# Adapter gathers through DRAM during gate/up, and an earlier order of loads, splits and sums at two stage passages, in a four-layer LoRA kernel

### Which function is being tuned?

```python
def reference(x, ids0, ids1, ids2, ids3, ...):
    # layer 0: one 512x512 weight, 8 experts of rank 16, top 2 of a router, with a bias for the sequence's language
    x = x + einsum(x, W0) + 2 * einsum(einsum(x, A0), gates, B0)
    # layer 1: one 512x512 weight with a bias, adapter ids1[b] of 32
    x = x + einsum(x, W1) + b1 + 2 * (x @ A1[ids1]) @ B1[ids1]
    # layer 2: gate, up (512 -> 1376) and down (1376 -> 512), each with an adapter ids2[b] of 16
    gate, up = lora(x, W_gate, A_gate, B_gate), lora(x, W_up, A_up, B_up)
    x = x + lora(silu(gate) * up, W_down, A_down, B_down)
    # layer 3: an adapter ids3[b] of 64, with no weight of its own
    x = x + (x @ B3[ids3]) @ A3[ids3]
    return x
```

### What was edited?

- The down B adapters and both adapters of layer 3 are gathered into DRAM scratch, one sequence in each of the gate/up tiles 3 to 10, and read from there in large transfers. Layer 3's B adapter is read four times over the partitions and split there, instead of split first and stacked by sixteen transfers; that split is of 2,048 columns instead of 512.
- Layer 1's B adapter is written to DRAM (high and low) and stacked from there with four transfers instead of sixteen.
- The second pair of gate/up weights is issued before the gathers of layer 2's B adapters; the fourth down weight is issued before the loads of layer 3's B adapter.
- Sums and splits are reordered: `sum_w(1)` ahead of `place_agu`, `sum_w(2)` ahead of `sum_rest(0)`, `split_gs(1)`, `split_w(2)` and the splits of the rank-16 product earlier, the second down tile's split ahead of gate/up's last additions. TensorE makes the gate/up rank-16 product one block earlier, and `p6(1)` ahead of `p3(0)`.

```diff
@@ SP: loads @@
             load_wgu(0)
+            sp.wait_ge(b1_lo_done, 1)
+            sp.dma_start(b1_dram[0], b1_hi).then_inc(b1_written, 16)
+            sp.dma_start(b1_dram[1], b1_lo).then_inc(b1_written, 16)
+            load_wgu(1)
+            sp.wait_ge(b1_written, 32)
+            for q in range(4):
+                sp.dma_start(b1_stack[quad(q)].bitcast(F32),
+                             b1_dram[q // 3].rearrange("(q r) n -> r q n", q=2 * NP)).then_inc(b1_stacked, 16)
             gather_b2()                      # now without the down columns
-            sp.wait_ge(b_lo_done, 1)
-            for h in range(HALVES):
-                stack13(b1_stack, 0, h, b1_stacked[h])
-            load_wgu(1)
             load_gs(0)
             load_gs(1)
             for f in range(2, NF):
                 load_wgu(f)
                 load_gs(f)
+                if f >= 3:
+                    gather_bdn(f - 3)
+                    gather_a3(f - 3)
+                    gather_b3(f - 3)
...
             sp.wait_ge(p7_done, NF)
-            gather(sp, l3a, 2, a_cols(a_raw[1], KR), a3_in)
-            gather(sp, l3b, 2, b_rows(1), b3_in)
-            for m in range(3, NF):
-                load_dn(m)
-            sp.wait_ge(b_lo_done, 2)
+            sp.wait_ge(a3_gathered, BATCH * 16)
+            sp.dma_start(a_raw[1], a3_dram[:, :]).then_inc(a3_in, 16)
+            load_dn(3)
             sp.wait_ge(up1_part, NF)
-            for h in range(HALVES):
-                stack13(b3_stack, 1, h, b3_stacked)
-            for m in range(NF, TILES):
+            sp.wait_ge(b3_gathered, BATCH * 16)
+            for q in range(4):
+                sp.dma_start(b3_raw[quad(q)], b3_dram[:, :]).then_inc(b3_in, 16)
+            for m in range(4, TILES):
                 load_dn(m)
+            def gather_later(b, table, n, cols, dst, landed):
+                slot = sp.value_load(ids_sb[0:1, n * BATCH + b:n * BATCH + b + 1], min_val=0, max_val=table.shape[0] - 1)
+                sp.dma_start(dst, table[bass.ds(slot, 1), :, cols].rearrange("s r n -> (s r) n")).then_inc(landed, 16)
@@ TensorE @@
-                    if h == 1 and j == KD - 1:
+                    if h == 1 and j == 2:
                         pe.wait_ge(agu_placed, 1)
...
             p7(0)
             p6(0)
+            p6(1)
...
             p7(1)
-            p6(1)
             p3(1)
@@ ScalarE @@
             split_operand("B12_0")
+            stack_tgu(0)
...
             split_operand("T1_1")
-            stack_tgu(0)
...
             silu_1(0)
+            split_w(2)
             keep_s5(1)
             keep_s7(1)
             silu_0(1)
-            split_w(2)
...
                     split_dn(0)
                     split_act(0)
+                    split_dn(1)
+                    split_act(1)
                 silu_0(f)
...
-                elif m == 7:
-                    split_b13(1, b3_in)
+                elif m == 8:
+                    sc.wait_ge(b3_in, 64)
+                    hi(b3_flat, b3_raw).then_inc(b3_hi_done, 1)
@@ VectorE (the down splits as on ScalarE) @@
             split_gs(0)
+            split_gs(1)
             add_x(3, 0)
             split_operand("B12_0")
+            mask_tgu(0)
+            lo_tgu(0)
             add_x(3, 2)
...
-            mask_tgu(0)
-            lo_tgu(0)
             add_x(3, 3)
...
-            split_gs(1)
             mask_tgu(1)
...
             acts_of(0)
+            split_w(2)
             u2_of(1)
-            split_w(2)
@@ GpSimd @@
             sum_w(0)
+            sum_w(1)
             place_agu()
-            sum_w(1)
             for name in SUMS:
                 sum_x(name)
+            sum_w(2)
             sum_rest(0)
-            sum_w(2)
             sum_rest(1)
```

More of the change, by code:

```diff
@@ L123, in build @@
         adn_raw = at("adn_raw", 196, BATCH * NF * R, F32).rearrange("p (b n) -> p b n", b=BATCH)
-        b_lo = (at("b1_lo", 180, D, F32), at("b3_lo", 70, D, F32))
-        b_hi = (at("b1_hi", 182, D, F32), at("b3_hi", 116, D, F32))
+        b1_lo, b1_hi = at("b1_lo", 180, D, F32), at("b1_hi", 182, D, F32)
         b1_stack = at("b1_stack", 64, 2 * NP * D, F32R).rearrange("p (q n) -> p q n", q=2 * NP)
-        b3_stack = at("b3_stack", 56, 2 * NP * D, F32R).rearrange("p (q n) -> p q n", q=2 * NP)
+        b3_raw = at("b3_raw", 116, 2 * NP * D, F32)
+        b3_flat = at("b3_stack", 56, 2 * NP * D, F32R)
+        b3_stack = b3_flat.rearrange("p (q n) -> p q n", q=2 * NP)
         warm = at("warm", 64, HT, F32R)
@@ L174, in build @@
         bdn_dram = nc.dram_tensor("b2_down", (PR, 2 * NP * D), F32).ap()
+        b1_dram = nc.dram_tensor("b1_parts", (2, P, D), F32).ap()
+        a3_dram = nc.dram_tensor("a3_gathered", (P, BATCH * KR), F32).ap()
+        b3_dram = nc.dram_tensor("b3_gathered", (PR, 2 * NP * D), F32).ap()
         x_in = [[sem(f"x_in{h}{k}") for k in range(KD)] for h in range(HALVES)]
@@ L182, in build @@
         b2_gathered, bdn_gathered, bdn_in = sem("b2_gathered"), sem("bdn_gathered"), sem("bdn_in")
-        b1_stacked = [sem(f"b1_stacked{h}") for h in range(HALVES)]
-        b3_stacked = sem("b3_stacked")
+        b1_written, b1_stacked = sem("b1_written"), sem("b1_stacked")
+        a3_gathered, b3_gathered = sem("a3_gathered"), sem("b3_gathered")
         wgu_in = [sem(f"wgu_in{s}") for s in range(2)]
@@ L191, in build @@
             sem(n) for n in ("x0_hi", "x0_lo", "a0_hi", "a0_lo", "b0_hi", "b0_lo", "w0_hi", "w0_lo", "w1_hi", "w1_lo"))
-        b_hi_done, b_lo_done = sem("b_hi_done"), sem("b_lo_done")
+        b1_hi_done, b1_lo_done, b3_hi_done, b3_lo_done = (
+            sem(n) for n in ("b1_hi_done", "b1_lo_done", "b3_hi_done", "b3_lo_done"))
         a_cast, a1_placed, a3_placed, agu_placed, adn_cast, adn_placed = (
@@ L249, in a_cols, with b_rows @@
             return lambda b: dst[:, b * n:(b + 1) * n]
-        def b_rows(n):
-            return lambda b: b_lo[n][b * R:(b + 1) * R, :]
+        def b_rows(b):
+            return b1_lo[b * R:(b + 1) * R, :]
         def wait_t_added(eng, m):
@@ L303, in _ @@
             sp.dma_start(bias1_sb, bias1[:, :]).then_inc(bias1_in, 16)
[L305 to L310, removed]
             def gather_b2():
@@ L321, in gather_b2, with rows_of, gather_bdn, gather_a3 @@
                                      b2_gathered, 16)
-                    sp.dma_start(bdn_dram[rows, q * D:(q + 1) * D],
-                                 l2b[bass.ds(slot, 1), :, gu_cols:gu_cols + D].rearrange("s r n -> (s r) n")).then_inc(
-                                     bdn_gathered, 16)
+            def gather_later(b, table, n, cols, dst, landed):
+                slot = sp.value_load(ids_sb[0:1, n * BATCH + b:n * BATCH + b + 1], min_val=0, max_val=table.shape[0] - 1)
+                sp.dma_start(dst, table[bass.ds(slot, 1), :, cols].rearrange("s r n -> (s r) n")).then_inc(landed, 16)
+            def rows_of(b):
+                return slice(b % 2 * R, (b % 2 + 1) * R), slice(b // 2 * D, (b // 2 + 1) * D)
+            def gather_bdn(b):
+                rows, cols = rows_of(b)
+                gather_later(b, l2b, 1, slice(NF * 2 * P, NF * 2 * P + D), bdn_dram[rows, cols], bdn_gathered)
+            def gather_a3(b):
+                gather_later(b, l3a, 2, slice(0, KR), a3_dram[:, b * KR:(b + 1) * KR], a3_gathered)
+            def gather_b3(b):
+                rows, cols = rows_of(b)
+                gather_later(b, l3b, 2, slice(0, D), b3_dram[rows, cols], b3_gathered)
             def load_wgu(f):
@@ L525, in adapter1 @@
                     if o == order[0]:
-                        pe.wait_ge(b1_stacked[h], NP * 64)
+                        pe.wait_ge(b1_stacked, 64)
                         t_stacked(u)
@@ L710, in _ @@
                 elif m == NF + 4:
-                    pe.wait_ge(b3_stacked, 2 * NP * 64)
+                    pe.wait_ge(b3_lo_done, 1)
                     t_stacked(6)
@@ L802, in stack_tgu @@
                 else:
-                    for i in range(HALVES):
-                        sc.wait_ge(b1_stacked[i], NP * 64)
+                    sc.wait_ge(b1_written, 32)
                 t = tgu_stack[:, h]
@@ L810, in stack_tgu, with split_b1 @@
                     hi(t[quad(3), g, :], t_own[quad(2 * g), :]).then_inc(tgu_hi, 1)
-            def split_b13(n, landed):
-                sc.wait_ge(landed, BATCH * 16)
-                hi(b_hi[n].bitcast(F32R), b_lo[n]).then_inc(b_hi_done, 1)
+            def split_b1():
+                sc.wait_ge(b1_in, BATCH * 16)
+                hi(b1_hi.bitcast(F32R), b1_lo).then_inc(b1_hi_done, 1)
             def split_operand(name):
@@ L914, in _ @@
             gating(0)
-            split_b13(0, b1_in)
+            split_b1()
             gated(0)
@@ L969, in _ @@
                     split_act(0)
+                    split_dn(1)
+                    split_act(1)
                 silu_0(f)
                 silu_1(f)
-            split_dn(1)
-            split_act(1)
             split_dn(2)
```

(33 more changed lines are left out.)

### What does the profiler show before the change?

The page is one execution under the profiler, slowest core; times in us unless marked ns, Lnnn a source line. Parts: engine busy times, 40 slices in busy tenths (PEclk is TensorE's granted clock), DMA queues, the critical chain, the costliest instruction groups (busy, mean ns, idle before and its releaser), DMA issues.

```text
span 317.4 us, 4204 instructions
## 1 busy us (share of the span) xinstructions
PE 281.5 (89%) x1333; PEld 231.7 (73%) x1333; DVE 202.8 (64%) x287; ACT 132.2 (42%) x198; POOL 154.5 (49%) x238
## 2 busy tenths in 40 slices
PE   7999999929838898999999999999419998999993
PEld 5776878818626676888888888887318887888882
DVE  3868767366774489978787877756036428646443
ACT  4825333043292464365535553543044335533202
POOL 0244499701750295865586558454604632634300
PEclk9999999978978999999999999999958999999999
DMA  6955533834002004431343223016143353224003
GB/s 200 390 136 142 154 111 93 209 81 132 3 0 66 0 2 132 132 116 50 103 132 108 76 83 100 2 28 129 30 141 105 105 160 102 66 66 160 7 0 132
DMA packets 19151, 31.63 MB, mean 100 GB/s; under 512 B 5690, under 2 KB 7354, under 8 KB 18874
## 3 DMA queue, kind: packets, MB, share of 16 engines
q1 hardware_dynamic: 18234, 29.86, 32.1%
q0 software_dynamic: 896, 1.51, 1.9%
HBM read 27.17 MB, written 3.80 MB: 98 GB/s over the span
## 4 chain that ended last, share of the span: by engine, by line
PE 50%; SPq 22%; DVE 6%; issue 6%; POOL 6%; DMA 4%; ACT 4%; DVEq 0%; ACTq 0%; POOLq 0%
PE bank L402 14%; PE bank L403 13%; PE bank L404 13%; SPq L310 6%; PE bank L414 4%; PE bank L421 4%; SPq L244 3%; SPq L245 3%; SPq L319 2%; POOL wraw L1336 2%; SPq L317 2%; DMA dn_raw<-in_w 2%; DMA ids_sb<-in_ids 2%; ACT tgu_stack L758 2%; SPq L322 2%
## 5 line engine op out<-in xcount | busy, mean ns | idle before, releaser
L1425 POOL TENSOR_TENSOR s<-s,s 128x512 f32<-128x512 f32 x11 | 17.3, 1569 | 47.0 <-ACT s L863 47.0
L1013 DVE TENSOR_TENSOR dns<-dn_raw,dns 128x512 fp32r<-128x512 f32 x22 | 15.7, 713 | 36.8 <-ACT dns L758 36.8
L402 PE MATMUL bank<-actv,dns 128*128 128x512 f32 x88 | 35.2, 400 | 0.0
L403 PE MATMUL bank<-actv,dns 128*128 128x512 f32 x88 | 35.1, 399 | 0.0
L404 PE MATMUL bank<-actv,dns 128*128 128x512 f32 x88 | 34.7, 394 | 0.0
L1013 DVE TENSOR_TENSOR ws<-wraw,ws 128x1792 fp32r<-128x1792 f32 x11 | 23.5, 2136 | 17.0 <-ACT ws L758 17.0
L758 ACT ACTIVATE dns<-dn_raw 128x512 fp32r<-128x512 f32 x22 | 13.8, 627 | 46.1 <-PE bank L404 24.7
L758 ACT ACTIVATE ws<-wraw 128x1792 fp32r<-128x1792 f32 x11 | 18.7, 1703 | 30.2 <-POOL wraw L1336 30.2
L1385 POOL CAST adn<-adn_raw 128x64 fp32r<-128x64 f32 x22 | 7.2, 330 | 43.5 <-PE bank L414 43.4
L1336 POOL TENSOR_TENSOR wraw<-wraw 128x256 f32<-128x256 f32 x33 | 27.6, 850 | 0.9
L402 PE MATMUL bank<-xb,ws 128*128 128x512 f32 x44 | 18.6, 422 | 8.2 <-ACT s L849 6.6
(11 more groups left out here) (185 smaller groups left out, 773.1 us busy)
## 6 DMA issues: line engine op xcount, KB each, us to landing
wraw<-in_w SPq DMA_DIRECT2D x22, 256.0 KB, 2.9
gs_raw<-b_tiles SPq DMA_DIRECT2D x44, 128.0 KB, 2.7
dn_raw<-in_w SPq DMA_DIRECT2D x22, 256.0 KB, 2.8
x_sum<-in_xt SPq DMA_DIRECT2D x8, 256.0 KB, 5.9
out_t<-x_sum SPq DMA_DIRECT2D x8, 256.0 KB, 2.3
b_stack<-b_hi SPq DMA_DIRECT2D x24, 64.0 KB, 2.0
b_tiles<-in_l2b SPq DMA_DIRECT2D x8, 176.0 KB
w_raw<-in_w SPq DMA_DIRECT2D x4, 256.0 KB, 5.6
```

What stands on the lines that cost most here:

```text
L402: nc.tensor.matmul(psum, w_hi_, x_hi_, start=start, stop=False, skip_group_check=True)
L403: nc.tensor.matmul(psum, w_hi_, x_lo_, start=False, stop=False, skip_group_check=True)
L1013: return v.tensor_tensor(out_, raw, hi_, ALU.subtract)
L1425: nc.gpsimd.tensor_tensor(s5, s5, s7, ALU.add).then_inc(s57_done, 1)
```

### How fast was the old version?

| | before |
|---|---|
| median of 3 runs | 320.82 us |
| the profiled execution, its time | 319.32 us |
| its span | 317.4 us |
| TensorE (PE) busy | 281.5 us, 89% |
| VectorE (DVE) busy | 202.8 us, 64% |
| ScalarE (ACT) busy | 132.2 us, 42% |
| GpSimd (POOL) busy | 154.5 us, 49% |
| granted TensorE clock, mean | 0.961 |

### Did it help?

Faster: a run takes 6.5% less time than it did.

The changed kernel takes 298.76 us (median of 4, 298.63 to 299.86) against 320.13 us for the kernel before in the same comparison: a ratio of 0.935 (95% interval 0.929 to 0.940), 21.4 us less. The profiled execution took 299.86 us, with a span of 298.0 us and a mean granted clock of 0.98 (0.961 before).

What follows compares the result with a forecast made beforehand. TensorE was taken to bound the kernel, nearly fully used except at the passages into gate/up and down. 320.8 - 9.5 - 13.5 = 297.8 us, with 1 us allowed for new waits: 299 us predicted, between 294 and 305.

Steps and rivals of the forecast that it cites:

- Into down: Passage from gate/up into down: gathers moved from ahead of the fourth down weight and stack writes removed, forecast to save 13.5 us.
- The idle time of 10.7 us: Before down tile 3: TensorE's 10.69 us idle behind sixteen gathers was to go, the fourth down weight landing well before.
- the 2 us of low clock: In down, after TensorE's idle: 28 us at a clock of 0.93 were said to cost 2 us more.
- The further 1 us: In down: a wait of about 1 us behind the sixteen stack writes was to go with them.
- The way through DRAM: One load and four copies replace gathers ahead of the fourth down weight; twenty-four gathers in gate/up fit SP gaps unseen by TensorE.
- Into gate/up: Passage into gate/up: shorter TensorE waits for an addition, a kept product and an adapter split, forecast to save 9.5 us.
- 1 us allowed for new waits: At the passage into gate/up: 1 us added to the forecast time for waits the change might create.
- The first wait: Into gate/up: TensorE's 5.8 us wait for an addition to x was to vanish with weights issued some 25 us earlier.
- 1.6 us of low clock: Into gate/up: about 1.6 us of low clock behind the 5.8 us wait for an addition to x was to go.
- the second wait: Into gate/up: TensorE's 6.2 us wait for a kept product was to shorten by 1 us through earlier rank-16 masking, not end.
- The wait of 1.1 us for an adapter's split: Into gate/up: TensorE's 1.1 us wait for a split of adapter weights was to go.
- count as nothing: Moves around gate/up tile 2: counted as zero, only shifting waits between ScalarE, GpSimd and TensorE.

### Why was the prediction right, and where its steps were not?

The forecast was 299 us, the measurement 298.8 us. The main cause of the gain is the order of issue on the SP queue, in two places, and in the first of them GpSimd's order with it. At the passage into down sixteen adapter gathers of about 1 us each stood ahead of the fourth down weight, and TensorE idled 10.7 us for it. With those gathers put back into the changed kernel the wait returned (11.5 us) and the kernel took 312.5 us, 13.7 us more. At the passage into gate/up the second pair of weights was issued at 57 us, and its sums and splits stood in front of additions to x; two moves alone in the kernel before, that load ahead of the stack writes and GpSimd's sums ahead of another job, took 7.1 us off (313.7 us). Those two sizes sum to 20.8 of the 21.4 us, or to 20.2 us if every kernel is measured against the kernel before beside it.

- **Into down: 13.5 us were forecast, 13.7 us measured by undoing it, and the same stretch of the trace is 13.6 us shorter.** The idle time of 10.7 us and the 2 us of low clock behind it went as forecast. The further 1 us did not: I had put the wait before the down B adapter (1.08 us before) down to the sixteen stack writes. It is 1.05 us without them, and also 1.05 us in a run that kept them. It comes from the adapter's own chain: VectorE must mask, ScalarE copy and VectorE subtract before TensorE can use the result. That chain stands behind a tile's split in VectorE's order and takes 2.2 us in both kernels: masked from 244.3 us in the changed one, used at 246.5 us (263.7 and 265.9 us before). A wait of 0.43 us at the second tile, which I had not counted, went instead. It is gone in the runs that split the second tile ahead of the last additions, and 0.42 us in those that keep the old order.
- **The way through DRAM is not what the gain needed.** The forecast counted on the gathers being moved out of the passage through DRAM, and did not ask whether their order alone would do. With two gathers put between each two down weights and nothing else sent through DRAM, the kernel before falls to 306.5 us, 14.2 us less. So DRAM is one way of getting the gathers out of the weights' way, and not the needed one; by the traces the same stretch is 1 us shorter in the changed kernel, 0.4 us of it through the second tile's wait. A first try at that order, at 312.9 us, shows what the order on SP decides: SP waited 9.6 us for a split with one weight still unissued behind it, and 6.1 us of that reached TensorE.
- **Into gate/up: 9.5 us were forecast, less 1 us allowed for new waits; the trace shows 7.3 us, counted from the first rank-16 product of layer 1 to the first down weight.** The first wait (5.8 us) fell to 0.4 us. With it 1.6 us of low clock behind it went: from its end to the end of the second wait the changed kernel needs 20.6 us, the kernel before 21.9 us, though the second wait is 0.3 us longer. That needed GpSimd's new order too: with its sums put back behind the placing of an adapter, a wait of 4.2 us returned and the kernel took 302.5 us. The wait of 1.1 us for an adapter's split went as well. Another 0.8 us, which was not forecast, went behind the second wait, where the low clock lasted less long (4 us instead of 5 us).
- **The term that was wrong is the second wait.** I took 1 us off its 6.2 us for the earlier masking of the rank-16 product. It is 6.5 us in the changed kernel. The two moves alone, with that product in its old place, gave the stretch between the two waits in 20.4 us against 20.6 us. What holds it is visible on ScalarE, whose copy of the finished bank is what TensorE waits for:

```profile
81.73 0.63 ACT L779 ACTIVATE b<-x_sum 128x512 fp32r<-128x512 f32 x1 [2.72 <-DVE x_sum L1097]
83.41 0.63 ACT L779 ACTIVATE xc<-t_raw 128x512 fp32r<-128x512 f32 x1 [1.05 <-POOL t_raw L1357]
85.46 0.63 ACT L779 ACTIVATE xc<-x_sum 128x512 fp32r<-128x512 f32 x1 [1.42 <-DVE x_sum L1097]
86.00 0.61 ACT L779 ACTIVATE t<-t_raw 128x512 fp32r<-128x512 f32 x1
86.52 0.58 ACT L869 ACTIVATE s<-bank 128x512 f32<-128x512 f32 x1
```

  TensorE had finished the products by 80.7 us. The copy (last line) comes at 86.52 us only, behind four splits in ScalarE's fixed order, three of which wait for sums and additions. An earlier copy was not tried, so this is read from the trace and not shown by a run.
- **Around tile 2: "count as nothing" holds for the waits, not for the clock.** The moved split trades waits of 1.31, 1.68 and 0.32 us for 0.99 and 2.05 us. Behind the longer one TensorE ran at a granted clock of 0.66 over 5 us, and the stretch up to down took 1.5 us more; 1 us had been allowed. With that order put back the clock there was 1.00 and the kernel took 298.1 us, no more than the changed one. The order is not the whole of it: in one run that kept the changed order, with waits of 0.97 and 2.05 us there, the clock was 1.00 as well.

So the mechanism was right in both places, and the closeness of the total is in part luck. The forecast took 22.0 us off 320.8 us. The steps read from the traces add up to 20.9 us, and the medians differ by 21.4 us from a kernel before that took 320.1 us in that comparison. The misses leave 1.1 us over: about 1.3 us too much for the second wait, 1 us too much for the down adapter and 0.5 us more lost to the clock at tile 2, against gains of 0.4 and 0.8 us that were not counted and smaller ones. What hides this is the lower time of the kernel before and the spread between executions. The start shows this spread: the first rank-16 product of layer 1 begins between 46.1 and 47.9 us in four profiled executions of kernels with the old start, and between 46.3 and 47.5 us in four with the changed one. The 1.4 us by which the changed kernel's was late in the profiles (46.1 against 47.5 us) is thus no clear effect of the change. It is most of the difference between the 21.4 us of the medians and the 19.4 us of the two profiled spans.

### What carries over to other kernels?

Where one queue issues everything in order, read at each stage passage what stands ahead of the first weight that the next stage lacks, and put that weight first; a run of small transfers can go between the weights as well as through DRAM. An earlier load pays in full only if its consumers are moved too, on every engine whose fixed order they share. Never let the queue wait for a computed result while a weight that the computation's own chain needs is still unissued. Read the granted clock behind a wait before you count the wait's cost, and in more than one execution.

### What did the runs show of the hardware?

The clock makes waits unequal. In the changed kernel a wait of 6.5 us was followed by a low clock (1.2 GHz instead of 2.4 GHz, with matmuls of 512 columns every 0.43 us instead of 0.23 us), and so was the one of 2.05 us; waits of 0.99 and 1.05 us were not. Neither was one of 2.28 us in the run with tile 2's order put back, nor one of 2.05 us, the same as in the changed kernel, in the run with GpSimd's sums put back: its clock from 118 to 126 us was 1.00, the changed kernel's 0.79. So the length of the last gap alone does not tell. The Trainium skill's page "TensorE: Matmul & The Clock Gate", section "What's actually happening", says that the clock has two levels, set by how busy TensorE has been recently; by that rule too the last gap alone does not decide, and these traces agree.

GpSimd's instructions stretch while VectorE subtracts. The same three sums of the second weight pair took 2.25 us with VectorE idle (in the run with GpSimd's sums put back behind the placing of the adapter) and 3.49 us in the changed kernel, while VectorE split x. Here GpSimd, then VectorE, in the changed kernel:

```profile
50.92 3.49 POOL L1357 TENSOR_TENSOR wraw<-wraw 128x256 f32<-128x256 f32 x3
...
108.10 2.44 POOL L1445 TENSOR_TENSOR s<-s,s 128x512 f32<-128x512 f32 x1 [3.31 <-ACT s L883]
```

```profile
52.70 2.96 DVE L1034 TENSOR_TENSOR xa<-x_sum,xa 128x512 fp32r<-128x512 f32 x3
...
107.37 2.02 DVE L1034 TENSOR_TENSOR ws<-wraw,ws 128x1792 fp32r<-128x1792 f32 x1
```

The addition at 108.10 us took 2.44 us, where the same addition for the first tile took 1.29 us; VectorE's weight split ran until 109.39 us, 1.29 us into it. The Trainium skill's page "SBUF — State Buffer", section "Who interferes with whom", says that a VectorE instruction with two SBUF inputs contends with a GpSimd instruction that reads SBUF. These rows agree; no run here isolates it.

A gather of 32 KB cost SP about 1 us between starts (8.1 us for eight), and it took 1.7 to 2.1 us to land (medians), whether layer 3's rows went on chip or to DRAM. Reading the adapter back in four transfers of 256 KB took 7.3 us to land in the changed kernel, about four times the single gather, and no wait of TensorE is put down to it.
